# Layer two of a two-layer graph convolution for the asked places only: chunks turned by DMA, scattered, gathered and turned back, in place of a spilled adjacency

## What was changed

No group is spilled. A chunk of the adjacency is padded to 25 words of two tiles, and lies in its slot by itself. As soon as a chunk is evicted, SyncE turns it with a transposing DMA (SBUF to SBUF) into one of three ring buffers, so that each partition holds the row of one destination. GpSimd scatters the rows to an HBM table by an index that lets only asked places through. After layer one GpSimd gathers the rows of 128 x 3 context places per block of the batch, TensorE turns them back (`turn_fill`), ScalarE and VectorE copy them from PSUM, and TensorE sums them with the features of layer two (`sum_fill`). Block 0 does this ahead of the last layer, blocks 1 to 3 between its matmuls. SLOTS goes from 3 to 2; a slot's words are written again once their chunk has been turned. The own features go through a table as well, and so does `dis`.

```diff
-SLOTS = 3
+SLOTS = 2
+TURN_RING = 3
+SCATTER_LAG = 12
+CW = -(-NH // 2)
+ROW_WORDS = CW * P
+ROW_BYTES = 2 * ROW_WORDS
+FILL = 8
+CTX_WORDS = CTX * CW
+FILLS = -(-CTX_WORDS // FILL)
+FILLS_A_CHUNK = 2
...
 # SyncE
-            for g in range(NSPILL):
-                for k in range(SPILL_PARTS):
...
-                    sp.wait_ge(evicted, pairs_before(g) + b)
-                    sp.dma_start(spill[g, :, c:e], at(adj_at[g % SLOTS] + c, e - c, U8)).then_inc(spilled[g % SLOTS], 16)
+            for g in range(NG):
...
+                for dd in range(chunks_of(g)):
+                    k, used = ring_of(g, dd)
+                    sp.wait_ge(evicted, pair_behind(g, dd))
+                    if used:
+                        sp.wait_ge(rows_out[k], 16 * used)
+                    sp.dma_start_transpose(turned_rows[k], adj16[g % SLOTS][:, dd * ROW_WORDS:(dd + 1) * ROW_WORDS]).then_inc(rows_turned[k], 16)
+                if g >= 2:
+                    write_own(g - 2)
...
 # GpSimd
+            def scatter_rows(upto):
+                for g in range(NG):
+                    for dd in range(chunks_of(g)):
+                        n, d = fetched_before(g) + dd, first_chunk(g) + dd
+                        if n < scattered[0] or pair_behind(g, dd) + SCATTER_LAG > upto:
+                            continue
+                        k, used = ring_of(g, dd)
+                        pool.wait_ge(rows_turned[k], 16 * (used + 1))
+                        nc.gpsimd.indirect_dma_start(adj_rows, bass.IndirectOffsetOnAxis(ap=asked[:, d:d + 1], axis=0),
+                            turned_flat[k], None, bounds_check=NP - 1, oob_is_err=False).then_inc(rows_out[k], 16)
+                        scattered[0] = n + 1
...
+                            scatter_rows(fetch_after(g, dd * NQ2 + q))
                             pool.wait_ge(filled, fetch_after(g, dd * NQ2 + q))
...
+                for k in range(TURN_RING):
+                    pool.wait_ge(rows_out[k], 16 * turns_of(k))
+                pool.wait_ge(y_done, NG)
+                for b in range(BB):
+                    for c in range(CTX):
+                        k = b * CTX + c
+                        if b >= 2:
+                            pool.wait_ge(fill_turned, (b - 1) * FILLS)
+                        nc.gpsimd.indirect_dma_start(got_rows[k % (2 * CTX)], None, adj_rows,
+                            bass.IndirectOffsetOnAxis(ap=ccl[:, k:k + 1], axis=0)).then_inc(got[k % (2 * CTX)], 16)
...
 # ScalarE, eviction in layer one
-                    act.wait_ge(spilled[g % SLOTS], 16 * SPILL_PARTS * (g // SLOTS))
                     act.wait_ge(y_done, g - SLOTS + 1)
...
+                    while g >= SLOTS and behind < chunks_of(g - SLOTS) and behind * CW < m1:
+                        ring, used = ring_of(g - SLOTS, behind)
+                        act.wait_ge(rows_turned[ring], 16 * (used + 1))
+                        behind += 1
                     act.wait_ge(filled, gp + 1)
...
 # TensorE, behind layer one
+            def turn_fill(b, f):
...
+                for i in range(i0, i1):
+                    c, w = divmod(i, CW)
+                    if i == i0 or w == 0:
+                        pe.wait_ge(got[(b * CTX + c) % (2 * CTX)], 16 * (b // 2 + 1))
+                    ins = nc.tensor.transpose(fill_bf[f % 2][:, (i - i0) * P:(i - i0 + 1) * P],
+                                              got_words[(b * CTX + c) % (2 * CTX)][:, w * P:(w + 1) * P], ident16[:])
+                ins.then_inc(fill_turned, 1)
+            def sum_fill(b, f):
...
+                            ins = MM(ctx_sums[:, c * D3:(c + 1) * D3], ctx8[:, i, :, half], features(1, at_block),
+                                     start=(i == 0 and half == 0), stop=(i == CTX_WORDS - 1))
...
+            def last_layer(side):
...
+                        MM(fbank(n)[:, 0:w], featT[:, b * P:(b + 1) * P], fcW[:, c:c + w], start=True, stop=True).then_inc(fc_mm, 1)
+                        n += 1
+                        if side and b + 1 < BB:
+                            for f in range(FILLS_A_CHUNK * i, min(FILLS_A_CHUNK * (i + 1), FILLS)):
+                                turn_fill(b + 1, f)
+                            for f in range(FILLS_A_CHUNK * (i - 1), min(FILLS_A_CHUNK * i, FILLS)):
+                                if f >= 0:
+                                    sum_fill(b + 1, f)
             with pe.If(is_bad == 0):
-                for i, g in enumerate(ORDER):
...
-                    for b in range(NH):
-                        for dd in range(c):
-                            ins = spread(tile, 1, place2[i], b * c + dd, c)
-                    ins.then_inc(y2_done, 1)
+                spread_bias()
+                run_up(RUN_UP[2], psX[:, :])
+                for f in range(FILLS + 2):
+                    if f < FILLS:
+                        turn_fill(0, f)
+                    if f >= 2:
+                        sum_fill(0, f - 2)
+                last_layer(True)
```

More of the change, by code:

```diff
@@ L166, in tiles_of, with places_of, first_pairs, places_in @@
     return NH * chunks_of(g)
-def bytes_of(g):
-    return -(-tiles_of(g) // 2) * 2 * P
+def places_of(g):
+    return CPOS * chunks_of(g)
 def pairs_of(g):
-    return -(-tiles_of(g) // PAIR)
-def loads_of(g):
-    return LOADS_A_CHUNK * chunks_of(g)
+    return -(-places_of(g) // PAIR)
+def first_pairs(g):
+    return pairs_of(g) // 2
+def places_in(g, k):
+    return [(p, p // CPOS, p % CPOS) for p in range(k * PAIR, min((k + 1) * PAIR, places_of(g))) if p % CPOS < NH]
 def first_half(g):
-    return tiles_of(g) // 2 // PAIR * PAIR
+    return places_in(g, first_pairs(g))[0][1] * NH + places_in(g, first_pairs(g))[0][2]
+def pair_behind(g, dd):
+    return pairs_before(g) + -(-CPOS * (dd + 1) // PAIR)
 PICKS_AFTER = (4, 8, 6, 6, 6)
@@ L302, in gcn_kernel @@
         feat = sb("feat", [P, BB, P], F32)
-        ARENA = 181888
+        asked = sb("asked", [P, NH], I32)
+        place_i = sb("place_i", [P, BB * CTX], I32)
+        place_hi = sb("place_hi", [P, BB * CTX], I32)
+        ctx_own = sb("ctx_own", [P, BB * CTX, D], F32)
+        ctx_dis = sb("ctx_dis", [P, BB * CTX], F32)
+        ARENA = 180992
         arena = sb("arena", [P, ARENA], U8)
@@ L352, in gcn_kernel @@
         NEXT_B = MULT * (P - 1) * 4
-        same3, tails = (at(FREE + k * NEXT_B, NEXT_B, F32)[0:JH, :].rearrange("p (k q) -> p k q", k=MULT) for k in range(2))
-        assert FREE + 2 * NEXT_B <= SAME0 + SLOT_BYTES
+        OTHER0 = KEYS0 + TB
+        same3, tails = (at(OTHER0 + k * NEXT_B, NEXT_B, F32)[0:JH, :].rearrange("p (k q) -> p k q", k=MULT) for k in range(2))
+        assert OTHER0 + 2 * NEXT_B <= SAME0 + TURN_RING * ROW_BYTES and len(sort_plan()) % 2 == 0
         bit4 = at(0, 4 * TB, U32).rearrange("p (k n) -> p k n", k=4)
@@ L406, in gcn_kernel @@
         xt = at(E0 + 4 * RES_B + BATCH * 4, 4 * GC * D * 4, F32).rearrange("p (k h f) -> p k h f", k=4, f=D)
+        fcW, fcb = (at(k * OH_HALF, N * 4, F32) for k in range(2))
+        assert N * 4 <= OH_HALF
+        got_rows = [at(ADJ0 + k * ROW_BYTES, ROW_BYTES, U16) for k in range(2 * CTX)]
+        got_words = [at(ADJ0 + k * ROW_BYTES, ROW_BYTES, BF16) for k in range(2 * CTX)]
+        ctx16 = at(TURNED0, CTX * ROW_BYTES, U16)
+        ctx8 = at(TURNED0, CTX * ROW_BYTES, FP8).rearrange("p (m c two) -> p m c two", c=P, two=2)
+        assert 2 * CTX * ROW_BYTES <= SLOTS * SLOT_BYTES and CTX <= TURN_RING
         b_rows = at(E0, BANK * 4, F32)
@@ L524, in dis_w, with adj_tile, ring_of, turns_of @@
             return dis[:, c:c + w].rearrange("p (h o) -> p h o", o=1).to_broadcast((P, w, D))
[L526 to L536, removed]
+        def adj_tile(slot, p):
+            return adj8[slot][:, p // 2, :, p % 2]
+        def ring_of(g, dd):
+            n = fetched_before(g) + dd
+            return n % TURN_RING, n // TURN_RING
+        def turns_of(k):
+            return len(range(k, NH, TURN_RING))
+        def words_of(f):
+            return f * FILL, min((f + 1) * FILL, CTX_WORDS)
         WRITTEN = [min(q for q in range(NQ2) if s in PARTS_OF[q]) for s in range(NS)]
@@ L545, in write_subset, with write_piece @@
                           rows[:, s * SUBC // P:(s * SUBC + w) // P, :]).then_inc(ordered_out[WRITTEN[s]], 16)
[L547 to L554, removed]
+        fbank = lambda n: ps[n % 4]
+        out_v = out.rearrange("(p b) n -> p b n", b=BB)
+        def write_piece(eng, n):
+            b, j = divmod(n, len(OUT_W))
+            eng.wait_ge(fc_read, b * len(NCH) + sum(1 for c, w in NCH if c < OUT_AT[j] + OUT_W[j]))
+            eng.dma_start(out_v[:, b, OUT_AT[j]:OUT_AT[j] + OUT_W[j]], res[:, n % 4, 0:OUT_W[j]]).then_inc(stored[n % 4], 16)
         block = ctx.enter_context(nc.Block())
@@ L605, in _, with write_own @@
[L605 to L611, removed]
+            def write_own(g):
+                sp.wait_ge(x_set, g + 1)
+                c, w = first_chunk(g), chunks_of(g)
```

(174 more changed lines are left out.)

234 lines of the change are left out of this document (99 added, 135 removed).

## What the kernel has to compute

```python
NUM_SERVICES, NUM_EDGES, EMB_DIM, CONTEXT = 6250, 200000, 32, 3    # batch 512
def gcn_conv(x, W, b, src, dst, n):
    h = x @ W
    s, d = concatenate([src, arange(n)]), concatenate([dst, arange(n)])
    deg = segment_sum(ones, d, n)
    dis = where(deg > 0, rsqrt(maximum(deg, 1e-12)), 0.0)
    return segment_sum(h[s] * (dis[s] * dis[d])[:, None], d, n) + b
g = relu(gcn_conv(service_emb, W1, b1, src, dst, NUM_SERVICES))
g = gcn_conv(g, W2, b2, src, dst, NUM_SERVICES)
x = concatenate([user_emb[user_idx], g[context_idx].reshape(512, -1)], axis=1)
return x @ fc_W + fc_b                                             # 512 x 6250
```

## Baseline

| what | value |
|---|---|
| median of 3 runs | 753.72 us (752.03 to 754.41) |
| profiled execution's span | 750.2 us |
| busy PE, DVE, ACT, POOL | 591.5, 609.9, 426.1, 192.2 us |
| HBM read, written | 45.41 MB, 44.21 MB |
| chain that ended last | PE 49%, DVE 44% |
| layer one's tiles, layer two, last layer (chain) | 323 to 588, 588 to 691, 703 to 746 us |

### Its profile

How to read it: one execution, slowest core, us unless ns; L and a number is a source line. 1 busy time by engine, 2 the same in 40 slices (tenths; PEclk the granted TensorE clock), 3 DMA queues, 4 the chain that set the end, 5 groups by cost and what they waited for, 6 DMA issues and landing times.

```text
span 750.2 us, 21978 instructions
## 1 busy us (share of the span) xinstructions
PE 591.5 (79%) x9487; PEld 553.8 (74%) x9487; DVE 609.9 (81%) x1454; ACT 426.1 (57%) x775; POOL 192.2 (26%) x181
## 2 busy tenths in 40 slices
PE   0443558657658655478989999999999999999897
PEld 0443558657558654478989999999999999998443
DVE  9999999999999999888999999999997311112576
ACT  4998089787898511245988888888877200000100
POOL 1100000020000000377777776878300000000600
PEclk9998679787798895589999999999999999999999
DMA  8000000000000000234655565566200699997387
GB/s 131 2 1 1 1 0 2 1 4 1 1 5 1 1 1 1 56 94 137 209 184 189 205 219 201 177 212 212 81 3 7 205 359 349 366 361 181 68 341 286
DMA packets 54839, 91.10 MB, mean 121 GB/s; under 512 B 21443, under 2 KB 42621, under 8 KB 54738
## 3 DMA queue, kind: packets, MB, share of 16 engines
q1 hardware_dynamic: 39746, 71.33, 26.9%
q0 software_dynamic: 5216, 9.91, 6.2%
q10 hardware_dynamic: 9776, 8.41, 3.5%
HBM read 45.41 MB, written 44.21 MB: 119 GB/s over the span
## 4 chain that ended last, share of the span: by engine, by line
PE 49%; DVE 44%; issue 2%; ACT 1%; DMA 1%; POOL 1%; SPq 0%; DVEq 0%; POOLq 0%
PE pp L1518 15%; PE pp L1536 14%; DVE arena L999 13%; DVE arena L1000 13%; PE psY L1536 11%; PE pp L1651 6%; DVE arena L986 3%; DVE arena L1178 3%; PE pp L1454 1%; DVE arena L1179 1%; DVE arena L1165 1%; POOL arena L686 1%; DMA arena<-ordered_keys,window 1%; DVE arena L994 1%; DVE arena L995 1%
## 5 line engine op out<-in xcount | busy, mean ns | idle before, releaser
L686 POOL DMA_INDIRECT arena<-ordered_keys,window x147 | 171.0, 1163 | 198.3 <-DMA ordered_keys<-arena 145.8
L823 ACT ACTIVATE arena<-pp 128x512 uint16<-128x512 f32 x308 | 171.1, 586 | 46.4 <-PE pp L1518 44.3
L1518 PE MATMUL pp<-arena 128*128 128x128 fp8e4 (+1 forms) x2401 | 188.2, 221 | 9.0 <-DVE arena L1179 9.0
L743 ACT ACTIVATE arena<-arena,neg_word 128x780 fp8e4<-128x780 bf16 (+1 forms) x200 | 170.1, 943 | 0.0
L1518 PEld LDWEIGHTS pp<-arena 128*128 128x128 fp8e4 (+1 forms) x2401 | 147.1, 97 | 9.6 <-issue 7.5
L1536 PE MATMUL psY<-arena 128*128 128x96 bf16 x2401 | 150.3, 206 | 0.9 <-ACT arena L823 0.7
L1536 PEld LDWEIGHTS psY<-arena 128*128 128x128 fp8e4 x2401 | 122.7, 98 | 2.4 <-ACT arena L823 1.1
L1178 DVE TENSOR_SCALAR arena<-arena 128x384 int32<-128x384 int32 (+7 forms) x224 | 109.9, 491 | 6.2 <-PE pp L1518 6.0
L999 DVE TENSOR_TENSOR arena<-arena 128x832 f32<-128x832 f32 (+4 forms) x121 | 107.4, 888 | 2.8
L1000 DVE TENSOR_TENSOR arena<-arena 128x832 f32<-128x832 f32 (+4 forms) x121 | 106.9, 883 | 0.0
L1536 PE MATMUL pp<-arena 128*128 128x96 bf16 x2401 | 102.4, 206 | 1.1 <-issue 1.1
(11 more groups left out here) (222 smaller groups left out, 558.4 us busy)
## 6 DMA issues: line engine op xcount, KB each, us to landing
arena<-adjacency_spill SPq DMA_DIRECT2D x120, 196.0 KB, 3.9
adjacency_spill<-arena SPq DMA_DIRECT2D x21, 768.0 KB
out_dram<-arena SPq DMA_DIRECT2D x12, 512.0 KB, 2.7
out_dram<-arena ACTq DMA_DIRECT2D x12, 512.0 KB, 2.9
adjacency_spill<-arena SPq DMA_DIRECT2D x7, 832.0 KB
arena<-adjacency_spill SPq DMA_DIRECT2D x22, 197.5 KB, 4.1
adjacency_spill<-arena SPq DMA_DIRECT2D x4, 640.0 KB
arena<-ordered_keys,window POOLq DMA_INDIRECT x147, 3.1
```

Source lines behind the costliest of these rows:

```text
L686: nc.gpsimd.indirect_dma_start(gath[:, k, q, :], None, ordered, bass.IndirectOffsetOnAxis(ap=window[:, q, d:d + 1], axis=0)).then_inc(gat[ ...
L743: ins = nc.scalar.activation(cols8[n % BUFS][:, 4 * u:4 * u + 4, 0:c1 - c0], high4[:, :, c0:c1], ACT.Sign, bias=neg_word[:, u:u + 1], satu ...
L823: nc.scalar.mul(adj16[g % SLOTS][:, m0 * P:m1 * P], bank(gp)[:, 0:(m1 - m0) * P], PAIR_SCALE).then_inc(evicted, 1)
L1518: ins = MM(bank(gp)[:, (n - n0) // 2 * P:((n - n0) // 2 + 1) * P], src_hot(h, n - a), dst_hot(h, n - a), start=n % 2 == 0, stop=n % 2 == 1 ...
```

## Measured

New time over old: 1.0926, so slower.

The changed kernel takes 824.16 us (818.61 to 826.81, 4 runs) against 754.07 us (752.03 to 755.24): ratio 1.0926, interval 1.0878 to 1.0973. The profiled execution has a span of 816.8 us, 66.6 us over the 750.2 us of before.

| kernel | first window fetch | first tile built | last aggregation | last layer begins | span |
|---|---|---|---|---|---|
| before | 311.3 | 323.5 | 587.5 | 703.0 | 750.2 |
| after | 362.6 | 373.7 | 683.9 | 727.8 | 816.8 |

What follows compares the result with a forecast made beforehand. TensorE was taken as the bound. With layer two, spill and reload removed, the last layer would start near 615 us and take 79; with 4 us for the last store and some clock loss, span near 706, time 710 us, range 690 to 800.

Steps and rivals of the forecast that it cites:

- the sum: From 588 us on: layer two, spill and reload removed, tail work added, last layer starting near 615, span near 706 us.
- In layer one TensorE's work is unchanged, so all hangs on whether the transposes keep up: In layer one: four chunks take about 20 us, one 819 KB chunk per 5 us, 165 GB/s, which transposes must match.
- up to twice as slow still fits: In layer one: plain copies moved 206 GB/s at DMA share 0.60, so transposes up to twice as slow fit.
- a landing time behind layer one: Behind 588 us: the last chunk's transposing DMA and scatter, 4 to 5 us each after landings of 3 to 4 us.
- The strongest way to the other side: In layer one: transposes at 8 us a chunk, eviction waits, 49 chunks end near 715, about 835 us; slower overall 0.34.
- about 44: Behind layer one: the old tail of about 158 us from 588 is replaced, bringing the span near 706 us.
- 27 us were forecast: From the end of layer one at 588 us, the last layer was to start near 615 us.
- 7 us stood for all three: Behind layer one: three gathers of 819 KB, 7 us at the reload's 362 GB/s.
- 10 stood: Ahead of the last layer: the fills that are left, the sums and the features, 10 us.
- 79 was forecast: Last layer: 43 us plus 36 us for three blocks' fills, 12 us each with waits for copies.

## Looking back

### Why the prediction was wrong

The forecast was 710 us, range 690 to 800; 824.16 us was measured, against 754.07 before. In the profiled executions (816.8 us against 750.2) two losses, 50.2 us ahead of layer one and 46.2 us in it, stand against a gain of 29.8 us behind it. Either loss alone was larger than the gain.

The step that failed first is one that the sum did not have. It began at the end of layer one and took the time until then as given, but the change also puts work ahead of layer one, on the queues that layer one starts from. GpSimd scatters 12 columns of 128 context places, one after the other, into the table of asked places. Most lanes of two columns in three hold the same place, 6249, and such a scatter is waited for 15 to 18 us, one of the third column 1.4 to 2.4 us. The chain runs from 187.7 to 342.7 us; SyncE writes the sorted keys only behind it, at 345.2 us instead of 306.7, twelve gathers of `dis` on GpSimd follow, and the first fetch for layer one comes at 362.6 us instead of 311.3. This is the main cause of the outcome and the larger of the two losses, 50.2 us. With the indices made ready earlier, so that the same chain ends at 263 us, the kernel took 784.7 us, 39.5 less, which is still 4% over before; with only the third column scattered, the first fetch came at 316.2 us and the time was 768.77 us in one run.

"In layer one TensorE's work is unchanged, so all hangs on whether the transposes keep up" was wrong too. Layer one went from 264.0 to 310.2 us, yet with the transposes kept and the scatters of chunk rows left out it took 267.1 us. A chunk keeps the DMA engines busy 5.2 us turned (5.7 us with scatters beside it) against 2.2 us copied, so "up to twice as slow still fits" had a size that was passed, but not by enough to matter alone. The row scatters matter: in the prediction they had a landing time behind layer one and no place in GpSimd's queue. There 147 fetches and 49 scatters, of 1.0 to 1.25 us with 0.3 us between them, are one line of work. With plain copies in place of the transposes GpSimd had no idle time but those gaps, and layer one took 288.7 us, 24.7 over before.

The other 21.5 us (310.2 less 288.7) come only where turning and scattering meet. The traces suggest how: beside transposes a fetch of sorted keys takes 5.5 to 9.3 us to land where the chain waits for it, against 2.7 to 4.4 us beside plain copies. While GpSimd can issue ahead, as it did with no row scatters, that costs almost nothing; with a full queue ScalarE waits for what is fetched, 58.4 us in layer one against 6.5 before. Waits for turned chunks in GpSimd's queue alone added 15.4 us in a kernel without row scatters. How the 21.5 us divide between late issue, slow landing and these waits stays open, since no run changed the landing alone.

The strongest way to the other side was said to be transposes at 8 us a chunk, for which eviction waits, giving about 835 us. The number was near by luck: chunks came every 6.3 us (310.2 / 49), eviction on ScalarE waited 0.3 us for turned chunks in all by the trace, and half of the loss lay before layer one.

The gain behind layer one was real but mis-sized: 162.7 us became 132.9, a gain of 29.8 us where the sum had about 44. From the last aggregation to the last layer 27 us were forecast and 43.9 measured: transpose 6.7, scatter 5.8, the first gather 11.3 where 7 us stood for all three, and 16 us of fills, sums and features where 10 stood. The last layer with the fills of three blocks inside took 84.2 us where 79 was forecast, which was right in kind.

### What to carry to other kernels

When work moves out of a stage, cost the preparation that it needs elsewhere, and look at which in-order queues that stands in or is waited for in: a scatter off the critical path still delays every fetch behind it. A transfer that takes the DMA engines' time also lengthens the landing of the small fetches beside it, so ask how far ahead those are issued. Add up the issues of an engine that only starts DMAs (count times duration and gap) as one does for a compute engine. And look at the values of indices, not only at their number: repeated destinations cost time even where every write is the same.

### What the runs showed of the hardware

- An indirect scatter of 128 words took up to 19 us from one start to the next where most lanes wrote one address, and about 2.8 us where only the third column was scattered. The Trainium skill (DMA: Bandwidth & Descriptors, Rules for kernel authors) says that destinations must be unique within one DMA, because each duplicate's write goes out on its own and one lands. The trace shows what the repeats take in time; which write lands no run here can show, since all of them write the same value.
- A transposing DMA of 819 KB inside SBUF kept SyncE's queue for 4.7 us in the median and the 16 engines for 5.2 us, or 5.7 us with scatters beside it, in packets of about 250 bytes (12.56 MB in 50,604 packets). A plain copy, with scatters beside it, kept the engines for 2.2 us in packets of about 3.1 KB. The Trainium skill (Advanced Engine Details and Errata, X-Bar Transpose (TRN2)) calls such DMAs as fast as regular ones; for this shape the measurement says some 2.4 times slower.
- With chunks being turned and the DMA share at 0.79 to 1.21 in slices of 50 us, the fetches that layer one's chain waited for took 5.5 to 9.3 us to land (changed kernel, 400 to 640 us); with plain copies, at a share of 0.46 to 0.64, 2.7 to 4.4 us.
- Rows that a bounds check drops still make packets: a scatter of a chunk came to about 140 packets (4,624 of q0, less 32 for each of 57 fetches, by 20 scatters) though only some 14 of its 128 rows were written (279 packets of 6,400 bytes by 20).
